# A three-layer kernel (Mamba block, experts, attention, experts): convolution taps applied to the projected rows, the first pair's B taken from PSUM, routing placed earlier, and routing rows copied from SBUF to SBUF

**Profiler page.** How to read it: one execution, slowest core, us unless ns; L and a number is a source line. 1 busy time by engine, 2 the same in 40 slices (tenths; PEclk the granted TensorE clock), 3 DMA queues, 4 the chain that set the end, 5 groups by cost and what they waited for, 6 DMA issues and landing times.

```text
span 269.5 us, 3240 instructions; the slowest of 8 cores (261.9 to 269.5 us)
## 1 busy us (share of the span) xinstructions
PE 196.5 (73%) x1152; PEld 121.9 (45%) x1152; DVE 198.3 (74%) x340; ACT 144.7 (54%) x216; POOL 116.3 (43%) x145
## 2 busy tenths in 40 slices
PE   6486565958675648969997756727886598785993
PEld 6364342522241313758884421213143257774881
DVE  2469999999989993578689867677744549972671
ACT  1136794358253420535662517999989945453551
POOL 5283298658886500557568403220000105442552
PEclk9978595688998897979999975557555579999799
DMA  6992760062000001800900000000000053006200
GB/s 76 234 286 106 227 215 2 10 226 78 0 0 0 0 2 22 292 0 6 308 5 0 0 0 2 0 0 2 0 2 0 0 179 137 0 5 255 75 2 19
DMA packets 7649, 18.71 MB, mean 69 GB/s; under 512 B 1249, under 2 KB 3154, under 8 KB 7634
## 3 DMA queue, kind: packets, MB, share of 16 engines
q1 hardware_dynamic: 7634, 18.51, 22.6%
HBM read 18.15 MB, written 0.36 MB: 69 GB/s over the span
## 4 chain that ended last, share of the span: by engine, by line
DVE 36%; PE 30%; issue 14%; DMA 10%; SPq 3%; POOL 3%; ACT 2%; POOLq 0%; DVEq 0%
PE pair L707 9%; DVE m_h L525 6%; DMA ew_raw_gate_up<-w_gate_up 5%; DVE a_d L991 4%; DVE m_hc L532 4%; PE bank L983 3%; PE bank L720 3%; DVE e_cu L792 3%; PE pair L1029 3%; DMA m_b_sb<-b_rows 2%; DVE e_xn L653 2%; DVE e_h L795 2%; PE bank L369 2%; DMA e_c<-mix 2%; DMA mix<-e_cT 1%
## 5 line engine op out<-in xcount | busy, mean ns | idle before, releaser
L775 POOL TENSOR_TENSOR e_h_lo<-e_h,e_h_hi 128x512 f16<-128x512 f32 (+1 forms) x36 | 39.7, 1106 | 46.1 <-ACT e_h_hi L755 46.1
L307 POOL TENSOR_TENSOR m_h<-m_b_sb,m_dx 128x512 f32<-128x512 f32 x30 | 43.7, 1481 | 21.4 <-DVE m_hc L532 12.1
L707 PE MATMUL pair<-e_x_hi,ew_gate_up_hi 128*128 128x256 f16 x136 | 38.2, 281 | 3.2 <-DVE e_h L795 3.2
L707 PE MATMUL pair<-e_x_lo,ew_gate_up_hi 128*128 128x256 f16 x136 | 38.3, 281 | 0.0
L707 PE MATMUL pair<-e_x_hi,ew_gate_up_lo 128*128 128x256 f16 x136 | 38.2, 281 | 0.0
L369 PE MATMUL bank<-m_hc,const_ident 128*128 128x512 f32 x64 | 37.2, 716 | 0.0
L434 ACT ACTIVATE pair<-m_delta,mw_small 128x255 f32<-128x255 f32 x56 | 23.2, 461 | 23.9 <-DVE m_h L525 23.9
L792 DVE TENSOR_TENSOR e_cu<-pair,e_c 128x512 f32<-128x512 f32 x32 | 21.9, 686 | 19.1 <-PE pair L707 13.4
L749 ACT ACTIVATE pair<-pair 128x512 f32<-128x512 f32 x32 | 18.6, 582 | 27.2 <-PE pair L707 27.2
L525 DVE TENSOR_TENSOR_SCAN m_h<-pair,m_h 128x1024 f32<-128x1024 f32 x14 | 31.9, 2277 | 0.0
L755 ACT ACTIVATE e_h_hi<-e_h 128x512 f16<-128x512 f32 (+1 forms) x36 | 21.6, 601 | 7.4 <-DVE e_h L795 7.1
(11 more groups left out here) (219 smaller groups left out, 382.8 us busy)
## 6 DMA issues: line engine op xcount, KB each, us to landing
e_c<-mix SPq DMA_DIRECT2D x16, 512.0 KB, 6.1
m_b_sb<-b_rows SPq DMA_DIRECT2D x8, 512.0 KB, 7.2
ew_raw_gate_up<-w_gate_up SPq DMA_DIRECT2D x4, 512.0 KB, 11.5
ew_raw_down<-w_down SPq DMA_DIRECT2D x2, 384.0 KB, 12.6
mw_conv_rows<-w_conv_rows SPq DMA_DIRECT2D x1, 640.0 KB, 7.7
ew_raw_down<-w_down SPq DMA_DIRECT2D x1, 320.0 KB, 12.6
own_x<-x SPq DMA_DIRECT2D x2, 128.0 KB, 6.1
mw_in_w<-w_in_w SPq DMA_DIRECT2D x1, 256.0 KB, 8.2
```

The lines of the kernel that those rows point to most:

```text
L307: ins = self.nc.gpsimd.tensor_tensor(self.h[:, pair % 4, :, c], self.b_sb[:, 2 * m:2 * m + 2], self.dx[:, b, c:c + 1].to_broadcast([P, 2, ...
L707: ins = self.nc.tensor.matmul(bank[:, k * T:(k + 1) * T], w[:, e, side], x[:, b], start=(i == 0), stop=(i == 2))
L775: self.nc.gpsimd.tensor_tensor(self.h_lo[:, k, own], self.h[:, k, own], self.h_hi[:, k, own], ALU.subtract).then_inc(self.s["h_lo_ready"], 1)
```

**Starting point.**

| | us |
|---|---|
| median of 3 runs (lowest, highest) | 271.75 (269.8, 272.11) |
| span of the profiled execution (slowest core) | 269.5 |
| spans of the eight cores in it | 261.9 to 269.5 |
| first normalised x (`m_z`) starts | 12.00 |
| first scan starts | 34.34 |
| last scan starts / last product with C ends | 96.33 / 103.1 |
| idle of DVE for the end of the state sums | 4.48 |
| first product with a routing row starts | 111.37 |

**Task.**

```python
# per batch row: T=256 tokens, DM=128; Mamba D=256, N=16 states, K=4 taps
x = x + mamba(_layernorm(x))
x = x + ffn(_layernorm(x))
x = x + attention(_layernorm(x))
x = x + ffn(_layernorm(x))            # the same expert weights again

def mamba(x):                          # residual = x
    h = x * rsqrt(mean(x*x) + EPS) * rms_w
    x1, g = split(h @ in_W + in_b)
    xc = causal_depthwise_conv(x1, conv_w) + conv_b     # 4 taps per channel
    x1 = silu(xc)
    delta, Bm, Cm = split(x1 @ dbc_W + dbc_b)           # 16, 16, 16 columns
    delta = softplus(delta @ dup_W + dup_b)
    # state n: hs = exp(delta*A_n) * hs + delta*B_n*x1 ; y = sum_n hs*C_n
    return (silu(g) * y) @ out_W + out_b + residual

def ffn(x):                            # 16 experts, 8 chosen, and a shared one
    scores = sigmoid(x @ gate_w.T); combine = normalised top-8 * ROUTE_SCALE
    h_e = silu(x @ w_gate_e.T) * (x @ w_up_e.T)
    return sum_e combine_e * (h_e @ w_down_e.T) + shared(x)
```

**Patch.** The weights are no longer multiplied with the taps (`conv_rows`, a 640 KB load, and `fold_taps` are gone). `in_w` projects x first, ACT adds the bias, and the taps come after: for the first batch row channel half 0 on DVE with four chained operations, half 1 on PE with diagonal matrices. The second batch row is convolved on PE alone. ACT no longer splits expert weights ahead of the first silu; three pieces are split by ACT and DVE in the scans, and the last three by ACT and POOL there. B of the first pair is spread by PE into PSUM (`pick_b`), and the stores and loads that spread the rest of B are issued ahead of the `down` weights. The gates' silu moves behind the first scans, and for the second row behind the last. Routing of the first expert batch row starts three pairs earlier, the last two state sums come after the second expert step, and in the other expert rows normalisation goes to ACT and routing comes ahead of the step's products. Routing rows go straight from `cT` to `c` with 16 DMAs of 128 KB, where there were one store to DRAM and four loads of 512 KB.

```diff
-        y.eng.dma_start(self.mix[j], self.cT[:]).then_inc(self.s["mix_stored"], 16)
-        y.eng.wait_ge(self.s["mix_stored"], y.next(self.s["mix_stored"], 16))
         if j >= NB:
             y.eng.wait_ge(self.s["h_ready"], STEPS * (j - NB + 1))
-        for q, loaded in enumerate(self.c_loaded):
-            own = slice(q * GROUP, (q + 1) * GROUP)
-            y.eng.dma_start(self.c[:, b, own]..., self.mix[j:j + 1, own]....to_broadcast([P, GROUP * T])).then_inc(loaded, 16)
+        for e in range(NE):
+            y.eng.dma_start(self.c[:, b, e], self.cT[e:e + 1, j % 2]....to_broadcast([1, P, T])).then_inc(self.c_loaded[b][e // GROUP], 16)
...
+    def project_x(self, t, b, banks):
+        t.eng.wait_ge(self.s["hT_ready"], t.next(self.s["hT_ready"]))
+        for c, bank in enumerate(banks):
+            self.nc.tensor.matmul(bank, self.w["in_w"][:, c * P:(c + 1) * P], self.hT[:, b], start=True, stop=True).then_inc(self.s["x1_ps_ready"], 1)
+    def convolve(self, t, b, c, bank):
+        t.eng.wait_ge(self.s["x1_ready"], DC * b + DC)
+        for k in range(KC):
+            ins = self.nc.tensor.matmul(bank, self.tap[:, c, k], self.x1[:, b, c, k:k + T], start=(k == 0), stop=(k == KC - 1))
+        ins.then_inc(self.s["conv_ready"], 1)
+    def convolve_on_vector(self, v, b, c):
+        nc, x1, taps = self.nc, self.x1[:, b, c], self.w["conv_w"][:, c]
+        v.eng.wait_ge(self.s["x1_ready"], DC * b + c + 1)
+        v.link(nc.vector.tensor_scalar(self.xc[:], x1[:, 0:T], taps[:, 0:1], None, ALU.mult))
+        for k in range(1, KC):
+            ins = nc.vector.scalar_tensor_tensor(self.xc[:], x1[:, k:k + T], taps[:, k:k + 1], self.xc[:], ALU.mult, ALU.add)
...
+    def pick_first(self, t):
+        for n in range(2):
+            ins = self.nc.tensor.matmul(self.c_ps[:, n * T:(n + 1) * T], self.pick_b[:, n], self.bc[:, 0], start=True, stop=True)
+        ins.then_inc(self.s["picked_b"], 1)
     def first_input(self, v):
-        v.eng.wait_ge(self.b_loaded[0][0], 16)
+        v.eng.wait_ge(self.s["picked_b"], 1)
...
         @block.sync
-            for n in ("conv_rows", "in_w", "small"):
+            for n in ("small", "in_w"):
                 mw.load(y, n, w)
...
-            for to, of, loaded in ew.loads(w):
+            piece_loads = list(ew.loads(w))
+            for to, of, loaded in piece_loads[:7]:
                 sp.dma_start(to, of).then_inc(loaded, 16)
             mamba.spread_b(y, FIRST)
+            for to, of, loaded in piece_loads[7:]:
+                sp.dma_start(to, of).then_inc(loaded, 16)
...
         @block.scalar
-            mamba.residual(a, FIRST)
             a.eng.wait_ge(mw.loaded["small"], 16)
-            for piece in ON_SCALAR:
-                ew.upper_on_scalar(a, piece)
-            mamba.silu_x(a, FIRST, mamba.t1)
-            mamba.silu_gate(a, FIRST)
-            mamba.read_dbc(a, FIRST)
+            mamba.read_x1(a, FIRST, 0, mamba.t1[:, 0:T])
+            mamba.read_x1(a, FIRST, 1, mamba.y_ps[:, 0:T])
+            mamba.silu_x(a, FIRST, 0, mamba.xc[:])
+            mamba.silu_x(a, FIRST, 1, mamba.t2[:, 0:T])
+            mamba.read_dbc(a, FIRST, mamba.t1)
...
+                if b == FIRST and m in (3, 4, 5):
+                    ew.upper_on_scalar(a, m)
+                if b == FIRST and m == 7:
+                    ew.upper_and_scale_on_scalar(a, 8)
+                if b == SECOND and m == 3:
+                    experts.upper_x(a, 0)
+                if b == SECOND and m == 4:
+                    experts.squash(a, by_exp=True)
...
         @block.gpsimd
+                if b == SECOND and m in (0, 1):
+                    ew.lower_on_pool(g, 8, m)
+                if b == SECOND and m in (4, 5, 6, 7):
+                    ew.lower_on_pool(g, 6 + (m - 4) // 2, m % 2)
...
         @block.vector
-            for piece in range(PIECES - 2):
-                if piece not in ON_SCALAR:
-                    ew.upper(v, piece)
+            for piece in range(3):
+                ew.upper(v, piece)
                 ew.lower(v, piece)
...
-                if b == FIRST and m in (2, 3):
-                    ew.upper(v, PIECES - 4 + m)
-                    ew.lower(v, PIECES - 4 + m)
+                if b == FIRST and m in (4, 6, 7):
+                    ew.lower(v, 3 if m == 4 else m - 2)
...
         @block.tensor
-                if pair == NB * PAIRS - 2:
-                    experts.transpose_comb(t)
-                mamba.add_states(t, pair)
+                if pair < NB * PAIRS - 2:
+                    mamba.add_states(t, pair)
             t.eng.wait_ge(mamba.s["scanned"], NB * PAIRS)
             for j in range(NB):
                 for s in range(STEPS):
                     experts.tensor_step(t, j, s)
                     if j == 0:
-                        if s == 0:
+                        if s == 1:
+                            mamba.add_states(t, NB * PAIRS - 2)
+                            mamba.add_states(t, NB * PAIRS - 1)
+                        if s == 2:
                             mamba.project_out(t, SECOND)
...
+                        if s == 6:
                             experts.transpose_comb(t)          # j == NB; it was s == 7
```

More of the change, by code:

```diff
@@ L152, in __init__, with piece, wait_lowered @@
         self.hi_ready = [self.sem(f"hi_ready{k}") for k in range(len(self.PIECES))]
-        self.bias_loaded, self.lo_ready = self.sem("bias_loaded"), self.sem("lo_ready")
+        self.lo_ready = [self.sem(f"lo_ready{k}") for k in range(len(self.PIECES))]
+        self.bias_loaded = self.sem("bias_loaded")
+    def piece(self, name, e):
+        return next(k for k, (n, own) in enumerate(self.PIECES) if n == name and own.start <= e < own.stop)
+    def wait_lowered(self, t, k):
+        t.eng.wait_ge(self.lo_ready[k], self.LOWERED[k])
     def hold_raw(self, memory):
@@ L179, in lower, with upper_and_scale_on_scalar, lower_on_pool @@
         v.eng.wait_ge(self.hi_ready[k], 1)
-        self.nc.vector.scalar_tensor_tensor(self.lo[n][:, own], self.raw[n][:, own], W_SCALE, self.hi[n][:, own], ALU.mult, ALU.subtract).then_inc(self.lo_ready, 1)
+        self.nc.vector.scalar_tensor_tensor(self.lo[n][:, own], self.raw[n][:, own], W_SCALE, self.hi[n][:, own], ALU.mult, ALU.subtract).then_inc(self.lo_ready[k], 1)
+    def upper_and_scale_on_scalar(self, a, k):
+        n, own = self.PIECES[k]
+        a.eng.wait_ge(self.loaded[k], 16)
+        self.nc.scalar.activation(self.hi[n][:, own], self.raw[n][:, own], ACT.Copy, scale=W_SCALE)
+        self.nc.scalar.activation(self.raw[n][:, own], self.raw[n][:, own], ACT.Copy, scale=W_SCALE).then_inc(self.hi_ready[k], 1)
+    def lower_on_pool(self, g, k, half):
+        n, own = self.PIECES[k]
+        middle = (own.start + own.stop + 1) // 2
+        own = slice(own.start, middle) if half == 0 else slice(middle, own.stop)
+        g.eng.wait_ge(self.hi_ready[k], 1)
+        self.nc.gpsimd.tensor_tensor(self.lo[n][:, own], self.raw[n][:, own], self.hi[n][:, own], ALU.subtract).then_inc(self.lo_ready[k], 1)
 class Mamba(Part):
@@ L249, in paddings, with make_pick_b @@
     def paddings(self, g):
[L251 to L259, removed]
+        self.nc.gpsimd.memset(self.x1[:, :, :, 0:KC - 1], 0.0).then_inc(self.s["padded"], 1)
+    def make_pick_b(self, g):
+        g.eng.wait_ge(self.s["pick_zeroed"], g.next(self.s["pick_zeroed"]))
+        for base in (0, -64):
+            ins = self.nc.gpsimd.affine_select(out=self.pick_b[:], in_=self.pick_b[:], compare_op=ALU.not_equal, fill=1.0,
+                                               base=base, pattern=[[-1, 2], [0, P]], channel_multiplier=1)
+            if base == 0:
+                g.link(ins)
+        ins.then_inc(self.s["pick_b_made"], 1)
     def make_pick(self, g):
-        g.eng.wait_ge(self.s["pick_zeroed"], g.next(self.s["pick_zeroed"]))
         for base in (-NS, -64 - NS):
@@ L270, in norm, with residual_norm @@
     def norm(self, g, b):
-        nc, konst, half = self.nc, self.konst, self.k.half
-        nrm = [self.nrm[:, b, k] for k in range(7)]
-        mean, var = self.mv[:, b, :, 0], self.mv[:, b, :, 1]
[L276 to L287, removed]
+        nc, both = self.nc, self.nrm[:, b, 0]
+        var = self.mv[:, b, :, 1]
+        g.eng.wait_ge(self.s["stats_ready"], g.next(self.s["stats_ready"]))
+        g.link(nc.gpsimd.tensor_scalar(both, var, 1.0 + RMS_EPS, LN_EPS * RMS_EPS, ALU.mult, ALU.add))
+        nc.gpsimd.tensor_tensor(self.nrm[:, b, 1], both, self.k.half[:], ALU.pow).then_inc(self.s["norm_ready"], 1)
+    def residual_norm(self, g, b):
+        nc = self.nc
+        nrm = [self.nrm[:, b, k] for k in range(6)]
+        mean, var = self.mv[:, b, :, 0], self.mv[:, b, :, 1]
+        nc.gpsimd.tensor_scalar(nrm[2], mean, -1.0, None, ALU.mult)
+        g.link(nc.gpsimd.tensor_scalar(nrm[3], var, LN_EPS, None, ALU.add))
+        g.link(nc.gpsimd.tensor_tensor(nrm[3], nrm[3], self.k.half[:], ALU.pow))
```

(148 more changed lines are left out.)

245 lines of the change are left out of this document (119 added, 126 removed).

**Forecast.** The prediction took the kernel as a series of stages, each with its own limit, changed where the chain of waits passes. Gains 8 + 1 + 6 + 4 = 19, less 1, gave 253.5 us, range 244 to 263.

**After the run.** Slower: a run takes 65.5% more time than it did.

The changed kernel takes 448.07 us (447.52 to 450.5 us) where the kernel before took 271.13 us beside it: a ratio of 1.6545, 95% interval [1.6459, 1.663]; that is four executions of each. The forecast was 253.5 us, with a range of 244 to 263. All eight cores are alike (spans of 443.7 to 446.0 us).

The account below looks back on a forecast made before the run.

Parts of the forecast that it names:

- way to the slower side: Routing-row copies reread one partition, stalling three expert rows 7 us each; POOL's pieces delay scans 4 us: about 278 us, slower 0.03.
- front: Start to first scan: ACT waits for no expert weights, the 640 KB load is gone; 8 us gained.
- scans: DVE loses about 8 us of work and takes about 6 us, POOL gets six half pieces; net 1 us gained.
- way to the experts: Last product to steady expert steps, about 9 us: routing already over, 3 us is deferred work, 6 us gained.
- expert rows 1 and 2, attention: Expert rows other than the final ones: they already hid the DMA wait for routing rows, so no gain.
- last two expert rows: Between final expert rows DVE idled 5.5 us on DMA; one hop and routing a step earlier gain 4 us.
- less 1: Taken off the summed gains: 1 us for the two doubled splits on ACT and contention.

**Why the prediction was wrong.**

**The main cause.** An expert row is one pass of the nine expert steps over one batch row; there are four. The 64 copies of routing rows, 16 for each expert row, each read 1 KB of one SBUF partition 128 times, and they came in at 31 GB/s on average: 4.23 us for 128 KB. Sixteen copies take 68 us, while the nine expert steps that use them take about 18 us (1.97 us each in the trace of before). Four times 50 us is 200 us; DVE waited 213.5 us for rows. Put back to a spread through DRAM, with all else of the change kept, the kernel took 259.17 us in place of 448.07 us. Reading as many bytes in the same packets from 128 partitions instead of one gave 255.24 us. In the kernel before, the copies alone gave 461.22 us.

**The step that failed** was the price of the copies. The prediction counted them as one DMA hop in place of two, a gain of 4 us between the last expert rows. It had no row for what a copy of this kind costs: in the trace of before, the broadcasts read DRAM, and the reads of SBUF by DMA are stores from 16 partitions or more. Its own way to the slower side named the mechanism, one partition reread 128 times and copies slower than an expert step's use of them, but gave it 7 us for each of three expert rows and a chance of 0.03. The exposed cost was about 47 us for each of four rows, (448.07 - 259.17) / 4. With fast copies, from 128 partitions, the kernel took 255.24 us, inside the stated range of 244 to 263 us: the rest of the forecast holds in total, though not term by term.

**One partition, or four.** What the runs varied is one source partition against 128. Which partitions share the limit shows in the trace of the changed kernel: from 150 to 212 us the DMA engines moved 25 to 28 GB/s in most slices of 1.55 us, though 78% busy over the stretch, and 44 to 69 GB/s only where the last copy of a group of four neighbouring partitions met the first of the next group. Within a group, where copies from different partitions follow each other, the rate stayed at 26 GB/s. So the trace points to a limit that four neighbouring partitions share, and the 4.23 us of a copy are a mean over stretches at 26 GB/s (4.9 us between issues) and overlaps at twice that rate. No run varied this.

The Trainium skill, "SBUF — State Buffer", section "Door 1: The DMA port swizzle", states such a limit: partitions 0 to 3 lie on one DMA port (with 32 to 35) and 4 to 7 on another, a 1 MiB transfer on partitions 0 to 3 was measured there at 27.6 GB/s, and one on all 128 partitions at 328 GB/s. An estimate by that figure is 131,072 / 27.6e3 = 4.7 us a copy. The trace agrees: 25 to 28 GB/s in the quiet slices, and 4.23 us a copy on average because neighbouring groups overlap.

**What else could have been slow, and was not.** Small packets, or rereading as such: 16 loads from DRAM in packets of 1 KB, each reading the same 1 KB 128 times, gave 260.26 us, against 259.17 us with four loads. Copies from SBUF as such: from 128 partitions they landed in 2.1 us, faster than loads from DRAM (4.6 us). A fixed cost for each read: with 512 bytes in place of 1 KB a copy took 2.14 us in place of 4.23 us. Issue by SP: its 4.9 us for one issue is the queue holding it up, since it falls to a median of 0.60 us when the copies are fast.

**The other terms,** from the changed kernel with the copies alone put back to a store to DRAM and four loads, on the slowest core of each kernel:

| | forecast | measured | by |
|---|---|---|---|
| front | 8 us | 7.2 us | first scan at 27.16 us, was 34.34 us |
| scans | 1 us | -0.1 us | first to last scan start 62.13 us, was 61.99 us |
| way to the experts | 6 us | 6.4 us | second product with routing rows at 99.88 us, was 113.38 us: 13.5 us in all, less 7.1 |
| expert rows 1 and 2, attention | 0 | -3.0 us | second read of the last attention product at 208.68 us, was 219.20 us: 10.5 us left of 13.5 |
| last two expert rows | 4 us | 1.8 us | from that read to the last transpose 45.29 us, was 47.12 us |
| sum | 19 us, less 1 | 12.3 us | last transpose at 253.97 us, was 266.32 us; in medians 259.17 us against 271.86 us, ratio 0.954 [0.949, 0.960] |

The cores of one execution differ by several us. On the medians of the eight cores the same marks give 7.7, 0.4, 6.3, -4.0 and 0.1 us, 10.5 us in all: the first three terms and the loss in the middle hold on either count, the gain at the end does not.

The front came close to the forecast: ACT no longer stood behind weights, and the first silu of the changed kernel started at 15.05 us where it was 22.06 us, 7.0 us earlier and not some 9. The way to the experts came out at its forecast of 6 us, but in part by luck. The prediction read four pairs' states in PE's 5.15 us; the row counts 8 matrix products, and the page has 64 of them for 16 pairs, so they were the sums of the last two. It also counted about 9 us from the last product with C to the steady expert steps, where 103.1 to 110.03 us is 6.9 us. By its own rule, less 3 us of deferred work, that leaves 4 us. The two pairs' sums (3.44 us) do run inside the expert steps now; another 1.7 us came from a part it did not count, as from the last scan to the end of the last product with C it is 5.1 us where it was 6.8 us. The terms add up to 18 us, which from 271.75 us gives 253.75 and not 253.5 us.

Of the scans' forecast gain of 1 us little or nothing came. Most of the 3 us lost in the middle hang on a wait that the prediction ruled out. It said that the other expert rows hid the spread of their routing rows. That held for the kernel before, where the second row's first product waited for PE. The change moves that row's routing one to two steps later, and its first product then waited 5.16 us for the spread. When the copies were fast and all else the same, the wait was gone, and attention's first statistics stood at 122.26 us where they stood at 126.47 us with the wait and at 137.72 us before the change; the whole kernel took 255.24 us where it took 259.17 us.

The last term, 4 us between the final expert rows, was too large. DVE's wait there for rows (5.5 us on the slowest core, 3.6 to 5.5 us on all) is gone as forecast, but part comes back on the slowest core: the tail of attention now stands ahead of the third expert row's first product with a routing row, 6.3 us after the last attention product is read (208.68 to 215.02 us) where it was 3.4 us (219.20 to 222.62 us).

**What to carry to other kernels.**

Price a DMA by how many partitions it reads, not by its hops or bytes: 16 broadcasts out of single SBUF partitions took 68 us, where a store to DRAM and four broadcasts from there brought the first rows after 8.0 us. (Only the reading side was varied here.) If the trace of before has no row with that access pattern, the term has no price, and the range has to hold both ends or the copy has to be measured alone. Each move of an instruction that feeds a DMA should be checked against the place of its first user: the slack that hid a transfer before is part of what is moved.

**What the runs showed of the hardware that was not expected.**

- Copies that each read one SBUF partition 128 times came in at 31 GB/s on average, at 1 KB and at 512 bytes a packet alike: 25 to 28 GB/s while one group of four neighbouring partitions was read, and 44 to 69 GB/s where two groups overlapped. Copies of 128 KB over 128 partitions landed in 2.1 us, the median of 64.
- The DMA share in the profile says busy, not moving: from 150 to 212 us of the changed kernel the engines were 78% busy at 32 GB/s. In the kernel before they were 35% busy at 140 GB/s from 239 to 248 us.
- The queue took two copies at 0.6 us an issue; the third issue took 2.4 us and the fourth 5.0 us. With fast copies the median issue took 0.60 us.
- PE's clock fell as well: its mean granted clock was 0.721 of full speed on the slowest core where it was 0.816 before, a mix of stretches at 2.4 and at 1.2 GHz. PE had waited 102.8 us ahead of the experts' products, and one of 256 columns took 344 ns on average in place of 281 ns. In the expert rows that set nothing, since the routing rows came later still; and from the second row's last product with a routing row to the last read of the attention product it was 69.2 us, where it was 68.9 us before (medians of eight cores).
